# Expert attention of an eight-core adaLN kernel: gate steps in the opening's order, selectors behind GpSimd's sums, two banks for late look-ahead, new tables

### What does this kernel compute?

```python
q = (x @ w_q).reshape(b, n, HEADS, DIM_HEAD).transpose(0, 2, 1, 3)      # 8 heads of 64
k = (x @ w_k).reshape(b, n, HEADS, DIM_HEAD).transpose(0, 2, 1, 3)
gates = sigmoid((x @ w_gate).reshape(b, n, HEADS, EXPERTS).transpose(0, 2, 1, 3))   # 8 experts
sel = argmax(gates, axis=-1)
gm = one_hot(sel, EXPERTS) * gates
values = einsum('bhne,ehdk,bnd->bhnk', gm, value_experts, x)
sim = where(causal, einsum('bhid,bhjd->bhij', q * SCALE, k), min)
out = einsum('bhij,bhjk->bhik', softmax(sim), values)
out = einsum('bhne,ehkd,bhnk->bhnd', gm, output_experts, out).sum(axis=1)
```

### Which lines change?

The eight gate steps on VectorE become entries (`g00` to `g70`) of the opening's order. GpSimd builds the selector `gwide` before the split weights, and the four selectors `wide` behind its first four sums over experts instead of ahead of all of them. All sums of the opening over experts are GpSimd's. Steps of slots 14 and 15 use banks 6 and 7 only. Scores of every round wait for the last reader of their banks, not of round 0 alone. The opening and the slot table of the expert attention are new.

```diff
-        def by_pool(item):
-            return item[0] == "V" and item[1:2] in ("1", "3", "5", "7")
+        def by_pool(item, h, r):
+            return item[0] == "V" and (item[1:2] in ("1", "3", "5", "7") or (len(item) > 1 and (item, h, r) in FIRST[True]))
...
         SLOTS = {
             True: (
-                " |  | qk1 qk0 twice0",
-                " | V10 V00 x010 twice1 | x020 V60-",
-                " | x000 V21- | ",
-                " | V20- x030 | x040 V30-",
-                " | V40- | x041",
-                " |  | x060 V50",
-                "dup0 |  | x050",
-                "x061 | x051 V61- x070 | V70",
-                " | x100 x071 x110 x130 | V11 V01 x120",
-                " | x140 | ",
-                " | V31 | V41 x151",
-                " |  | x150 V51 last0 x161",
-                " |  | x171",
-                " |  | x160 x170",
-                " |  | dup1 x141",
-                " | V71 | last1",
+                " | qk1 qk0 | twice0",
+                " | V10 V00 x010 | V60- x000",
+                " | x020 twice1 | V21-",
+                " | V20- x040 | x041 x030",
+                " |  | V30- V40- dup0",
+                " |  | ",
+                "x060 V50 |  | x050 x061",
+                " | x051 V61- x070 | V70",
+                "x100 x110 x151 | x130 x071 V11 V01 x120 | ",
+                "V31 |  | x140 V41",
+                " | x170 | x150",
+                " |  | x161",
+                " | last0 V51 | ",
+                "x171 dup1 | x141 | ",
+                "x160 |  | ",
+                "V71 |  | last1",
             ),
...
         OPENING = {
             True: (
-                "V01 qk1 qk0 dup1 V00 V11 turn0 x100 x110 x000 x030 x010 V10 x150 x041 x120 "
-                "x020 V31 twice1 x151 x040 dup0 x141 V50 x051 x130 V51 x070 x050 x060 x161 x171 "
-                "x160 x071 x061 x170 x140 last0 twice0 last1 V70 V71 V41 "
+                "g00 g10 g20 g30 g40 g50 g60 g70 V01 qk1 dup1 twice1 V11 turn0 x100 x110 x141 x150 qk0 "
+                "twice0 V10 dup0 x020 x000 x030 x041 V31 x010 x120 x140 x051 x171 x151 V50 x061 x050 V51 "
+                "x130 x070 x040 x060 x160 x161 V71 x071 x170 last0 last1 V70 V41 V00 "
             ),
...
-                                take((what, h, r, f), p, (6, 7, 2, 4) if u >= NT and what != "last" else (6, 7))
+                                take((what, h, r, f), p, (6, 7, 2, 4) if NT <= u < 14 and what != "last" else (6, 7))
...
             def scores(u, r, par):
-                    if r == 0:
-                        for at in (2 + 2 * h, 3 + 2 * h):
-                            bank_handed_on(at)
+                    for at in (2 + 2 * h, 3 + 2 * h):
+                        bank_handed_on(at, r - 1)
...
         def att_pool(pool, moe):
+                pool.tensor_tensor(gwide ...).then_inc(*gt_pool.step("best"))
+                pool.wait_ge(*gt_pool.upto("best"))
                 for r in range(2):
                     rest_of_weights(pool, S, r)
-                for r in range(S.n):
-                    pool.tensor_tensor(wide[:, r] ...).then_inc(*gt_pool.step(f"wide{r}"))
-                pool.tensor_tensor(gwide ...).then_inc(*gt_pool.step("best"))
+            SELECTORS_AFTER = [step for step in FIRST[moe] if by_pool(*step)][:4]
+            def hot_rows(r):
+                pool.wait_ge(*gt_dve.upto("gm"))
+                pool.tensor_tensor(wide[:, r] ...).then_inc(*gt_pool.step(f"wide{r}"))
             def maxima(todo):
-                for item, h, r in [step for step in todo if by_pool(step[0])]:
+                for item, h, r in [step for step in todo if by_pool(*step)]:
...
                     pool.tensor_tensor(V1[:, r % 2, c, h, :], v[:, 0], v[:, 1], ALU.add).then_inc(*S.v_pool.step(f"a{name}", r))
+                    if (item, h, r) in SELECTORS_AFTER:
+                        hot_rows(SELECTORS_AFTER.index((item, h, r)))
...
             def maxima(todo):
                 for what, h, r in plan_dve(todo, moe):
-                    if what == "qk":
+                    if is_gate_step(what):
+                        gate_step(dve, int(what[1]))
+                    elif what == "qk":
...
-            gates_dve(dve)
             att_dve(dve, True)
```

More of the change, by code:

```diff
@@ L373, in adaln_kernel @@
         gt_act = steps("gt_act", ["exp", "hot", "best"])
-        gt_pool = steps("gt_pool", ["ones", "wide0", "wide1", "wide2", "wide3", "best"])
-        gt_dve = steps("gt_dve", ["add", "gate", "max", "eq", "prio", "max2", "hot", "gm"])
+        gt_pool = steps("gt_pool", ["ones", "best", "wide0", "wide1", "wide2", "wide3"])
+        GATE_STEPS = ["add", "gate", "max", "eq", "prio", "max2", "hot", "gm"]
+        gt_dve = steps("gt_dve", GATE_STEPS)
         f_in = sem("f_in")
@@ L1230, in steps_in, with is_gate_step @@
             return [(what, h, p + ahead) for steps in parts for what, h, ahead in steps if p + ahead < ROUNDS[moe]]
+        def is_gate_step(what):
+            return what[0] == "g"
         def is_item(what):
@@ L1240, in bank_turns @@
         def bank_turns(moe):
-            turns, holder, age = {}, {}, dict.fromkeys(range(8), -1)
+            turns, holder, age, left = {}, {}, dict.fromkeys(range(8), -1), {}
             def take(key, p, banks):
@@ L1250, in take @@
                 holder[at] = evicted(*key[0:2], key[3]), p, key[2]
+                left[at, p] = holder[at][0], key[2]
                 age[at] = len(turns)
@@ L1265, in bank_turns @@
                             for f in (0, 1) if what == "qk" else (None,):
-                                take((what, h, r, f), p, (6, 7, 2, 4) if u >= NT and what != "last" else (6, 7))
-            return turns
+                                take((what, h, r, f), p, (6, 7, 2, 4) if NT <= u < 14 and what != "last" else (6, 7))
+            return turns, left
         ROUNDS = {True: 4, False: 8}
-        TURNS = {moe: bank_turns(moe) for moe in (True, False)}
+        TURNS, LEFT = ({moe: bank_turns(moe)[n] for moe in (True, False)} for n in range(2))
         def ends_of_tiles(moe):
@@ L1328, in plan_dve @@
                     continue
+                if is_gate_step(what):
+                    steps.append((what, h, r))
+                    continue
                 steps += [(what, h, r)] + sums
@@ L1331, in plan_dve @@
                     steps.append(("M", h, r))
-                sums = [("sum" + what, h, r)] if what[0] == "V" and not by_pool(what) else []
+                sums = [("sum" + what, h, r)] if what[0] == "V" and not by_pool(what, h, r) else []
             return steps + sums
@@ L1341, in pe_names @@
                     return sum([[(f"qk{h}0", r), (f"qk{h}1", r)] if what == "qk" else [(f"last{h}" if what == "last" else item_name(h, what), r)]
-                                for what, h, r in todo if what not in ("dup", "twice", "turn")], [])
+                                for what, h, r in todo if what not in ("dup", "twice", "turn") and not is_gate_step(what)], [])
                 def dve_names(todo):
@@ L1346, in dve_names @@
                     return sum([[(n.format(h=h), r) for n in kinds[what]] if what in kinds else [(item_name(h, what), r)]
-                                for what, h, r in plan_dve(todo, moe)], [])
+                                for what, h, r in plan_dve(todo, moe) if not is_gate_step(what)], [])
                 def act_names(todo):
@@ L1353, in pool_names @@
                 def pool_names(todo):
-                    return [(f"{w}{item_name(h, what)}", r) for what, h, r in todo if by_pool(what) for w in "bca"]
+                    return [(f"{w}{item_name(h, what)}", r) for what, h, r in todo if by_pool(what, h, r) for w in "bca"]
                 def maxima(name, names):
@@ L1426, in maxima @@
                         pe.transpose(bank_of(moe, what, h, r)[0:NT, 0:P], mcol[:, h], ident).then_inc(*S.m_pe.step(f"last{h}", r))
-                    elif what not in ("dup", "twice"):
+                    elif what not in ("dup", "twice") and not is_gate_step(what):
                         maxima_item(what, h, r, r % 2)
@@ L1490, in scores, with bank_handed_on @@
                 last.then_inc(*S.s_pe.step(f"s{u}"))
[L1492 to L1501, removed]
+            def bank_handed_on(at, p):
+                if (at, p) in LEFT[moe]:
+                    name, r = LEFT[moe][at, p]
+                    pe.wait_ge(*(S.m_act if name in ("V0", "V1") else S.m_dve).upto(name, r))
             def weighted(j, r, par):
@@ L1508, in weighted @@
                     if r == 0:
-                        bank_handed_on(0)
-                        bank_handed_on(1)
+                        bank_handed_on(0, -1)
+                        bank_handed_on(1, -1)
                 if moe:
                     for h in range(2):
-                        pe.wait_ge(*(S.v_pool.upto(f"aV{j}{h}", r) if j % 2 else S.m_dve.upto(f"sumV{j}{h}", r)))
```

(44 more changed lines are left out.)

### Where does the old version spend its time?

One profiled execution on the slowest core, in us unless ns is written; L12 is line 12 of the kernel. 1 busy time (PEld: TensorE's weight loads), 2 busy tenths in 40 slices (PEclk: granted clock), 3 DMA queues, 4 the chain that ended last, 5 costly groups with the idle time before them and its releaser, 6 DMA issues.

```text
span 1366.8 us, 20986 instructions; the slowest of 8 cores (1361.7 to 1366.8 us)
## 1 busy us (share of the span) xinstructions
PE 1165.7 (85%) x6008; PEld 664.2 (49%) x6008; DVE 906.1 (66%) x1346; ACT 662.8 (48%) x889; POOL 597.8 (44%) x493
## 2 busy tenths in 40 slices
PE   5769999989998647989989977999999996798767
PEld 2546767666666434555543334555555542122123
DVE  3878888888785368878864446667677634677222
ACT  3446666665655332355330024666666633276623
POOL 7746565655553234866830002666666660000000
PEclk9779999999999768999999998999999998599969
DMA  5000000000000100000000000000000020000000
GB/s 170 14 1 3 3 3 3 3 3 4 3 3 2 39 1 1 21 27 25 1 1 16 28 15 6 7 7 7 7 7 1 1 76 0 1 1 1 1 0 8
DMA packets 8747, 17.80 MB, mean 13 GB/s; under 512 B 3200, under 2 KB 5120, under 8 KB 8096
## 3 DMA queue, kind: packets, MB, share of 16 engines
q1 hardware_dynamic: 8640, 16.47, 3.9%
HBM read 15.81 MB, written 0.66 MB: 12 GB/s over the span
## 4 chain that ended last, share of the span: by engine, by line
PE 56%; DVE 17%; ACT 14%; issue 11%; POOL 1%; DVEq 1%; ACTq 0%; POOLq 0%
PE PS L1518 6%; PE PS L1573 5%; PE PS L1464 4%; PE PS L1485 4%; PE PS L1486 3%; DVE arena L1808 2%; PE PS L2046 2%; PE PS L2068 2%; PE PS L643 2%; PE PS L2032 2%; PE PS L1530 2%; DVE arena L2181 2%; PE PS L722 2%; PE PS L645 2%; PE PS L644 2%
## 5 line engine op out<-in xcount | busy, mean ns | idle before, releaser
L1743 POOL TENSOR_TENSOR arena<-arena 128x896 f32<-128x896 f32 (+6 forms) x154 | 201.1, 1321 | 60.9 <-ACT arena L1663 60.2
L1663 ACT ACTIVATE arena<-PS 128x1024 f32<-128x1024 f32 (+3 forms) x192 | 124.5, 650 | 196.6 <-PE PS L1489 97.3
L1808 DVE TENSOR_REDUCE arena<-PS 128x1 f32<-128x512 f32 (+3 forms) x288 | 150.6, 552 | 71.9 <-PE PS L1467 40.7
L1485 PE MATMUL PS<-QA,KA 128*128 128x512 f32 (+3 forms) x288 | 118.7, 413 | 2.7 <-DVE QB L1776 2.5
L1518 PE MATMUL PS<-arena 128*64 128x512 f32 (+3 forms) x576 | 114.0, 502 | 0.5 <-issue 0.3
L1464 PE MATMUL PS<-KA,QA 128*128 128x512 f32 (+3 forms) x288 | 101.8, 403 | 9.9 <-ACT QA L1634 7.1
L1739 POOL TENSOR_TENSOR arena<-arena,one_col 128x1024 f32<-128x1024 f32 x22 | 41.3, 1893 | 151.2 <-ACT arena L1663 88.3
L2181 DVE TENSOR_REDUCE arena<-PS 128x1 f32<-128x512 f32 x128 | 82.5, 686 | 27.5 <-PE PS L2046 26.7
L1486 PE MATMUL PS<-QB,KB 72*128 72x512 f32 (+3 forms) x288 | 100.7, 351 | 0.0
L1464 PEld LDWEIGHTS PS<-KA,QA 128*128 128x128 f32 x288 | 54.4, 198 | 56.9 <-issue 52.8
L1074 DVE TENSOR_TENSOR arena<-PS,arena 128x512 f32<-128x512 f32 x64 | 44.1, 689 | 55.1 <-PE PS L722 42.4
(11 more groups left out here) (347 smaller groups left out, 2828.2 us busy)
## 6 DMA issues: line engine op xcount, KB each, us to landing
scan_w<-in_proj SPq DMA_DIRECT2D x3, 1024.0 KB, 13.7
arena<-in_moe_v SPq DMA_DIRECT2D x4, 512.0 KB, 4.7
arena<-in_moe_out SPq DMA_DIRECT2D x4, 512.0 KB, 4.6
scan_w<-in_ffn_experts SPq DMA_DIRECT2D x1, 2048.0 KB, 11.2
scan_w<-in_scan_out SPq DMA_DIRECT2D x1, 1024.0 KB, 18.7
arena<-in_att_qk SPq DMA_DIRECT2D x8, 128.0 KB, 2.1
arena<-in_mod SPq DMA_DIRECT2D x1, 768.0 KB, 7.5
xT<-in_x SPq DMA_DIRECT2D x1, 512.0 KB, 4.3
```

Of the source, the lines that this page charges most:

```text
L1485: mm(o, KA[:, par, h, P * j:P * j + P], QA[:, par, h, q0:q1], start=True, stop=False, skip_group_check=True)
L1663: act.activation(Pq[:, j % 2, h, P * j:T], bank(2 + 2 * h, 2)[:, P * j:T], ACT.Exp).then_inc(*S.s_act.step(f"e{u}"))
L1743: pool.tensor_tensor(acc[:, h, P * j:T], acc[:, h, P * j:T], Pq[:, j % 2, h, P * j:T], ALU.add).then_inc(*S.s_pool.step(f"a{u}", r))
L1808: dve.tensor_reduce(dst, B[:, 0:n], AX.X, ALU.max).then_inc(*S.m_dve.step(name, r))
```

### How long did it take before?

| | before |
|---|---|
| median of 3 runs | 1366.38 us (1364.88 to 1375.52) |
| profiled execution, its own time | 1368.31 us |
| span in its profile (slowest core) | 1366.8 us |
| spans of all cores | 1361.7 to 1366.8 us |
| granted TensorE clock, all cores | 0.925 to 0.930 |
| busy: TensorE / weight load | 85% / 49% |
| busy: VectorE / ScalarE / GpSimd | 66% / 48% / 44% |

### What was predicted before the run?

It took the opening as bound by one engine waiting for another and the rounds as nearly filled by TensorE. Gains of 9 us in the opening and 1 us in the rounds gave 1356 us, 8 times in 10 between 1348 and 1364.

### Faster or slower?

Run time went down by 0.54%.

| | before | after |
|---|---|---|
| median of 20 runs each | 1369.12 us | 1363.66 us |
| ratio to before | | 0.9946 (95% interval 0.9927 to 0.9965) |
| profiled execution, its own time | 1368.31 us | 1358.41 us |
| span in its profile (slowest core) | 1366.8 us | 1356.6 us |
| spans of all cores, mean | 1364.3 us | 1353.3 us |

What follows compares the result with a forecast made beforehand.

Steps and rivals of the forecast that it cites:

- The turning of the gates: Opening, TensorE: with banks 6 and 7 empty it starts at about 486.7 us, 10.6 us earlier, ending near 493.4 us.
- the opening: Opening of the expert attention: first scores at 518 to 521 us instead of about 530, gain 9 to 12, 9 kept.
- the gate steps on VectorE: Opening, VectorE: the gate steps keep their place, with "hot" done at 486.6 us.
- the move of four selectors: Opening, GpSimd: the four selectors fit beside three added sums, as GpSimd is busy only 7.2 of 20.5 us.
- the stretch from the turning's end to the first scores: Opening, from 493.4 us: 20.5 + 4 us, and up to 3 us for waits.
- about 4 us of TensorE for qk0 and V00: Opening, behind the turning: both must still be done on TensorE, about 4 us, with one short wait for qk0's copies.
- the tables: Four rounds: TensorE is busy 36.2 of 40 us, so the new tables win little, 1 us in all.
- The way to the other side: Four rounds: banks 6 and 7 alone late double TensorE's idle 3.8 us of 40; kernel 1375 us; slower by over 1%: 0.03.

### Why was the prediction right in its direction and wrong in its parts?

**The main cause.** The kernel became 0.5% faster (ratio 0.9946) because the opening of the expert attention got 15.4 us shorter, mean of the cores, and the four rounds behind it 7.3 us longer; all other parts together gave 2.9 us. Shown by halves: the new opening with the old table and bank rule runs at 0.9906 of the kernel before, the new table and bank rule with the old opening at 1.0052. The predicted 1356 us (1348 to 1364) stands against 1363.66 us measured, at the very edge of the range. That it lies inside is in part luck: two errors of opposite sign, of 3 to 6 us in the opening and 8 us in the rounds, mostly cancelled.

**Right: the turning of the gates comes free.** The turning is the transpose, on TensorE, of the one-hot choice of experts, into banks 6 and 7. The prediction said that it need no longer wait for one head's projection (qk0) and a block of values (V00) to leave these banks, and would start when the gate step "hot", which makes the choice, is done. It does: TensorE's wait there ends with that step, and the turning starts 13.1 us behind the first gate product instead of 26.3.

**Mis-sized: the opening, 9 to 12 us forecast, 15.4 measured.** The prediction let the gate steps on VectorE keep their duration and their end at 486.6 us for "hot"; that term failed. It treated the move of four selectors (constants that GpSimd builds for the output stage) as a matter of room on GpSimd alone. In fact they had slowed VectorE: with the selectors beside them the four tensor_tensor gate steps took 1.16, 2.21, 1.42 and 2.21 us, without them 0.70 each. Put back ahead, and all else left as changed, the selectors made these steps 0.97, 2.20, 1.41 and 2.19 us and the first scores 2.8 us later. One selector took up to 2.34 us, no step was held longer than that, and before as well as with the selectors put back each of the four steps ended 0.54 to 0.55 us behind the end of one of the four selectors. The Trainium skill, in "SBUF — State Buffer", section "SBUF: two separate sides", says that a VectorE operation with two inputs in SBUF and a GpSimd operation that reads SBUF exclude each other for a whole instruction. The trace agrees: the reductions with one input took 0.70 us in both kernels. The rest is the turning itself, carried over at 6.65 us: on the slowest core it took 3.8, ahead of which TensorE had idled 2.1 us and not 14.4. That part differs from core to core: on another one the turning's first half alone took 3.64 us, at the lower clock; there the granted clock from the turning to the first scores was 0.71 in both kernels, and the opening gained 13.0 us. What the mean of 15.4 us has beyond that goes with a higher clock on the other cores.

**Close by luck: the stretch from the turning's end to the first scores.** Forecast were 24.5 us and up to 3 for waits; on the core where the turning ends at 488.5 us and the first scores start at 513.7, it took 25.2 us. But the sum began with the 20.5 us that lead to the first scores before, and so left out, without saying why, 5.5 us between the turning's end at 504.0 us and 509.5 us; the whole stretch had taken 25.8 us. In these 5.5 us TensorE had mostly waited for ScalarE's copies (3.35 and 1.13 us); in the changed kernel the first logits start 0.8 us behind the turning. It then added about 4 us of TensorE for qk0 and V00, which no row of before shows by themselves; after, they took 1.4 and 1.3 us. And TensorE, by whose work the sum goes, was busy 17.91 of 24.8 us there, VectorE 22.04.

**Wrong: the tables, 1 us of gain forecast, 7.3 us of loss measured.** The prediction priced the new tables by the room that TensorE had in a round, busy 36.2 of 40 us, and had no term for what a moved step can delay on another engine. The new table moves one weighting product of the second head (V51) from slot 11 to slot 12, behind a step of 1.22 us on VectorE. GpSimd's sum of it comes late, the split of the next round's weights behind that sum on GpSimd comes late, and the next projection waits for it 1.7 and 2.0 us at the ends of the first two rounds, 0.4 us before. With this one product back in slot 11 the wait at the end of the second round fell to 0.3 us and the rounds from 188.6 to 185.9 us. That leaves 4.6 us against before. Of these, about 2 us are there too when the table and the bank rule of before are put back and only the opening is new; for the rest no single step was tried, and its cause stays open.

**The lower clock is part of the loss.** On the slowest core the same matmuls of the rounds were busy 6.4 us longer than before (173.5 against 167.1 us), in stretches with a granted clock of 0.89, 0.97 and 0.95 instead of 0.96, 1.00 and 1.00; right behind the 1.96 us wait they start 0.43 us apart instead of 0.23. Over all cores TensorE was busy 4.5 us longer in the rounds and idle 2.7 us longer. With the new table and bank rule alone it was busy 2.1 us longer and idle 3.8; with the new opening alone busy 2.3 us longer, in the rounds of half of the cores, and not idle longer. So the clock's share is no fixed price of the table. What decides it on a core was not tried.

**The way to the other side** was put at the banks: two instead of four for late steps, doubling TensorE's idle time. TensorE did lose time in the rounds, but not there: with the old bank rule back, the rounds took 189.2 us. The rule matters for the old table. With it and two banks, behind the new opening, the rounds took 189.7 us, against 183.3 us with four. What the traces show there is a merge of the row maxima on VectorE that fell onto GpSimd's split of the weights and lasted 2.40 us instead of 0.16, at the end of the first round on all cores; that this is the whole of the difference was not tried.

**Not explained by the change's text:** the last part of the kernel, whose code is the same, took 3.1 us less in the mean of the cores of one profiled execution. It goes more with the new opening than with the tables: with the opening alone it took 249.1 us in the mean, with the new table and bank rule alone 250.7, against 251.6 before. On a core of before its first 32 projections took 15.70 us, on one after it 14.00, and the granted clock of that stretch was 0.89 and 1.00. Why the clock stood better there was not tried.

### What carries over to other kernels?

Before moving work onto an idle engine, look at what runs beside it: a short two-input VectorE operation in SBUF can last as long as the GpSimd operation that it meets (0.16 us became 2.40 here). In a table of interleaved steps follow each engine's own order to the end of the round: one step moved by a slot can delay what an in-order engine does next. Time a change of two parts by halves; here the better half alone reached 0.9906, and the interval of the whole, 0.9927 to 0.9965, only overlaps with the half's 0.9868 to 0.9943.

### What did the runs show of the hardware?

- A VectorE tensor_tensor of 128x4 elements, both inputs in SBUF, took 0.16 us alone and 2.40 us when GpSimd's 128x1024 operation of 2.36 us started beside it.
- GpSimd's selector of 64x1024 elements took 1.89 us behind its sums and up to 2.34 us beside VectorE's gate steps, so both sides lost.
- In one execution, cores with the same program took 41.7 to 45.8 us for the new opening, with a granted clock of 0.89 on one and 0.71 on another from the turning to the first scores. A single core's figure there carries some 4 us of clock.
